# Attention layer of a graph network: the flags of destination runs are made by GpSimd behind a chunk's gathers, not by VectorE

## Chip, core and metric

One NeuronCore of a Trainium2 chip runs the whole program. The metric is the device time of one execution in microseconds (us), as the median of the runs shown. The engines are TensorE (PE in the profile, PEld its weight loads), VectorE (DVE), ScalarE (ACT), GpSimd (POOL) and SyncE (SP). Each runs its own queue in order, and they meet at semaphores.

## What is computed

A graph of 3125 nodes and 53125 edges (sorted by destination) goes through a layer norm, two graph convolutions with a residual, another layer norm, and one attention layer with 16 heads of 32 columns (4 heads of 64, each split in two, and 8 of 32). The change touches the attention layer alone:

```python
h = (x @ W).reshape(n_nodes, heads, out_ch)
alpha_s = jnp.einsum('nhc,hc->nh', h, a_src)
alpha_d = jnp.einsum('nhc,hc->nh', h, a_dst)
e = jax.nn.leaky_relu(alpha_s[src] + alpha_d[dst], negative_slope=0.2)
m = jax.ops.segment_max(e, dst, num_segments=n_nodes)
ex = jnp.exp(e - m[dst])
denom = jax.ops.segment_sum(ex, dst, num_segments=n_nodes)
a = ex / (denom[dst] + 1e-16)
out = jax.ops.segment_sum(h[src] * a[:, :, None], dst, num_segments=n_nodes)
...
x_cat = jax.nn.elu(jnp.concatenate([out1, out2], axis=-1))
return residual + x_cat @ Wu + bu
```

## The kernel before

**Stages.** The two graph convolutions run up to about 855 us and leave a table of 528 floats for each node: 512 of `h` and 16 of `alpha_s`. The attention stage then goes over 25 chunks of up to 2304 edges (128 partitions with 18 consecutive edges each). A chunk belongs to one block of 125 destination nodes. The loops are unrolled by five chunks.

**One chunk.** GpSimd fetches the 2304 rows with 18 indirect DMAs (line 1796, 128 rows each), nine for each half. A half lies in one of five slots of `ring`, so that 2.5 chunks fit. Before the first gather of a half GpSimd waits until TensorE has finished with the half five before it (`f.used`, set at the end of `denominators`, line 1630). VectorE copies the 16 `alpha_s` columns out of the rows (`run_maxima`, line 1412, tile `ash`), runs a segmented maximum over the 18 edges of each partition (line 1415) and passes the partitions' last values to TensorE and ScalarE, which turn them round. `carry` and `whole_runs` complete the maxima of runs that go over several partitions, and leave in `fl` each run's maximum at its last edge. TensorE adds `fl` into nodes (`to_nodes`, line 1604), `node_maxima` and `edge_weights` on VectorE make the exponents, ScalarE takes `exp`, and `weigh` (line 1494) multiplies the 512 columns of each gathered row by its weights, in three instructions: 3 and 6 columns of edges for the first half, 9 for the second. TensorE then sums the rows into nodes (`sums`, line 1623).

**The flags.** A run is a stretch of edges with the same destination. For the segmented maximum VectorE needs, for each chunk: `same` (is the neighbour's destination the same), `fr` (is it that of the partition's first edge), `cc`, `pen` (minus 1e30 where a run begins, the scan's penalty), two parts of `cpk` and `frp` (the same for runs over several partitions), and `lastf` (1 at a run's last edge). They come from `dwin`, the destinations, and `cb`, the block's first node, by ten small instructions: one for `dwa` in `edge_hot` (line 1379) and nine in `edge_flags` (lines 1394 to 1405).

**Order of work.** It is written out by hand. VectorE's body for chunk k (`gat_vector`) is: weigh the first half of k; the result of k-2; `run_maxima` of k+1; weigh the second half of k; `carry` of k+1; sums of k-1; `whole_runs` of k+1; rows of k-1; `edge_hot` and `edge_flags` of k+2; `node_maxima` and `edge_weights` of k+1. So the weighing of a first half (tile group 1536 and 3072 columns wide) comes just ahead of the next chunk's `run_maxima`, and that of a second half (4608 wide) just behind it. GpSimd's queue in this stage holds the gathers alone. `Chain.step` makes an instruction raise a semaphore, and the engine waits for it before its next one.

Of the kernel before, what the change touches and what calls it, by code (L numbers as in the profile page):

```python
# [94 lines left out]
def gnn(nc, x, src, dst, gw1, gb1, gw2, gb2, gamma, beta, aw1, as1, ad1, ab1, aw2, as2, ad2, ab2,  # L95
        wu, bu, out):
    ctx = ExitStack()
    with ctx:
# [1188 lines left out]
        with phase_c:  # L1287
# [62 lines left out]
            s_tb = sem("s_tb")  # L1350
            s_fl = sem("s_fl")
            s_mx = sem("s_mx")
            s_r3 = sem("s_r3")
# [21 lines left out]
            def edge_hot(dve, ch, it, u):  # L1375


                dve.wait_ge(f.rec[u], (it + 1) * 16 * NREC)
                dve.tensor_scalar(dwa[:], dwin[:, u], cb[:, u, 1:2], None, ALU.subtract)
                ch.step(dve.tensor_scalar(dwb[:], dwin[:, u, 1:TILES + 1].unsqueeze(2).to_broadcast([P, TILES, 2]),  # L1380
                                          cb[:, u, 1:2], None, ALU.subtract))
                for g in range(2):
                    q = 2 * u + g
                    dve.wait_ge(f.used, it * (2 * UNROLL) + q + 1)
                    dve.tensor_tensor(hotb[:, q % SLOTS].rearrange("p j (n t) -> p j n t", t=2),
                                      iota_h[:].rearrange("p (n t) -> p n t", t=2).unsqueeze(1).to_broadcast(
                                          [P, HALF, P // 2, 2]),
                                      dwb[:, g * HALF:(g + 1) * HALF].unsqueeze(2).to_broadcast(
                                          [P, HALF, P // 2, 2]),
                                      ALU.is_equal).then_inc(s_hb, 1)  # L1390

            def edge_flags(dve, ch):

                ch.step(dve.tensor_tensor(same[:], dwa[:, 0:TILES + 1], dwa[:, 1:TILES + 2], ALU.is_equal))
                ch.step(dve.tensor_scalar(fr[:], dwa[:, 1:TILES + 1], dwa[:, 1:2], None, ALU.is_equal))
                ch.step(dve.tensor_tensor(cc[:, 1:2], same[:, 0:1], notp0[:], ALU.mult))
                ch.step(dve.tensor_tensor(cc[:, 0:1], cc[:, 1:2], fr[:, TILES - 1:TILES], ALU.mult))
                dve.tensor_scalar(cpk[:, 1:3], cc[:].unsqueeze(2).to_broadcast([P, 2, HEADS]), -1.0, BIG,
                                  ALU.add, ALU.mult)
                dve.tensor_scalar(pen[:, :, 1:TILES],  # L1400
                                  same[:, 1:TILES].unsqueeze(1).to_broadcast([P, HEADS, TILES - 1]), -1.0, BIG,
                                  ALU.add, ALU.mult)
                dve.tensor_scalar(frp[:], fr[:], -1.0, BIG, ALU.add, ALU.mult)
                ch.step(dve.tensor_scalar(lastf[:], same[:, 1:TILES + 1], -1.0, 1.0, ALU.mult, ALU.add))
                ch.step(dve.tensor_tensor(lastf[:], lastf[:], endc[:], ALU.max))

            def run_maxima(dve, ch, it, u):

                for g in range(2):
                    q = 2 * u + g  # L1410
                    rows_wait(dve, f, it, q)
                    last = dve.tensor_copy(ash[:, :, g * HALF:(g + 1) * HALF],  # L1412
                                           ring[:, q % SLOTS].rearrange("p (j n) -> p n j", j=HALF)[:, 2 * D:ROW3])
# [125 lines left out]
            def gat_vector(dve, ch, it, u, first=0, last=0):  # L1539
# [19 lines left out]
                if last == 0:  # L1559
                    edge_hot(dve, ch, *at(it, u, 2))  # L1560
                    edge_flags(dve, ch)
                if last < 2:
# [35 lines left out]
            def to_nodes(pe, it, u, js=range(TILES)):  # L1598
                k = it * UNROLL + u
                if js[0] == 0:  # L1600
                    pe.wait_ge(f.hot, it * 2 * UNROLL + 2 * u + 2)
                    pe.wait_ge(s_fl, k + 1)
                for j in js:
# [180 lines left out]
            def pool_phase(pool):  # L1784

                n = pool.value_load(niter_i[0:1, 0:1], min_val=UNROLL, max_val=MAXCH // UNROLL)
                with pool.Fori(0, n) as it:
                    for u in range(UNROLL):
                        pool.wait_ge(f.rec[u], (it + 1) * 16 * NREC)
                        for g in range(2):  # L1790
# [3 lines left out]
                            for j in range(HALF):  # L1794
                                t = g * HALF + j
                                pool.indirect_dma_start(  # L1796
                                    ring[:, q % SLOTS, j * ROW3:(j + 1) * ROW3], None, table3,
                                    bass.IndirectOffsetOnAxis(idx[:, u, t:t + 1], 0)).then_inc(f.rows[q % SLOTS], 16)

            def rows_wait(eng, f, it, q):  # L1800
                eng.wait_ge(f.rows[q % SLOTS], (it * 2 + (q // SLOTS + 1)) * 16 * HALF)

            FIRST, LOOP = 184, 155

            with nc.Block() as block:
# [5 lines left out]
                def _(pool):  # L1811
                    pool.memset(endc[:], 0.0)  # L1812
                    pool.memset(notp0[:], 1.0)
# [7 lines left out]
                    pool.affine_select(endc[:], endc[:], pattern=[[1, TILES]], compare_op=ALU.not_equal,  # L1821
                                       fill=1.0, base=1 - CAP, channel_multiplier=TILES)
                    pool.affine_select(notp0[:], notp0[:], pattern=[[0, 1]], compare_op=ALU.not_equal,
# [4 lines left out]
                def _(dve):  # L1828
# [4 lines left out]
                    ch.step(dve.memset(mx[:], 0.0))  # L1833
                    dve.sem_inc(s_et, 1)
                    dve.sem_inc(s_nf, 1)
                    dve.sem_inc(s_dc, 1)
                    dve.wait_ge(s_c3, 2)
                    edge_hot(dve, ch, 0, 0)
                    edge_flags(dve, ch)
                    run_maxima(dve, ch, 0, 0)  # L1840
# [3 lines left out]
                    edge_hot(dve, ch, 0, 1)  # L1844
                    edge_flags(dve, ch)
                    edge_weights(dve, ch, 0)
# [74 lines left out]
```

## Time and profile before

| | |
|---|---|
| median of three runs | 1738.25 us (1729.70, 1742.03, 1738.25) |
| the profiled execution | 1733.38 us; its span from first to last instruction 1731.6 us |
| busy over the span | PE 1495.6, VectorE 1269.2, GpSimd 707.3, ScalarE 512.0 us |
| the 450 gathers | 571.1 us of GpSimd, 1269 ns each in the mean |
| chain that ended last, by engine | PE 23%, issue 9%, GpSimd 7%, VectorE 7%, DMA 3% |

The table is the whole program's; the change lies in the stretch from about 865 to 1664 us, and has to be read there. The time outside the span is 1733.38 - 1731.6 = 1.8 us. Busy time of a gather on GpSimd is the time it takes to issue it; the rows land some us later.

### The profile page before, as it was taken

To read this page: it belongs to the slowest core of one execution; us is meant where nothing else is said; L and a number is where in the kernel's file an instruction comes from. 1 tells how busy PE (TensorE), PEld (TensorE's weight loads), DVE (VectorE), ACT (ScalarE), POOL (GpSimd) and SP (SyncE) were. 2 spreads that over 40 slices of the span, in tenths; PEclk is the share of its full clock that TensorE was granted. 3 is DMA by queue.
4 is the path that set the end of the run, shared out by engine and by line. 5 is a ranking of instruction groups with operands and counts; after the bars stand their busy time and mean duration, and the time that the engine had idled before them with its cause. 6 is when DMAs were issued, how large, how long until landed. Compare 5 with 4: busy or idle time off the path is not lost.

```text
span 1731.6 us, 35656 instructions
## 1 busy us (share of the span) xinstructions
PE 1495.6 (86%) x12040; PEld 1096.2 (63%) x12040; DVE 1269.2 (73%) x2773; ACT 512.0 (30%) x1220; POOL 707.3 (41%) x777
## 2 busy tenths in 40 slices
PE   3907999999939999999328999999999999999996
PEld 2805888888838777777225666656556566566564
DVE  7658867776736777777317878878877888888874
ACT  1623443344324333333112123122212313223221
POOL 1025322332200000000076785775785677786820
PEclk9957999999969999999758999988998999999998
DMA  7000000000150111111184565664565566575631
GB/s 158 2 3 5 19 21 20 17 17 18 28 128 27 43 49 40 43 46 41 44 241 131 161 193 152 173 189 127 150 196 158 142 178 178 151 197 162 180 84 29
DMA packets 110269, 170.63 MB, mean 99 GB/s; under 512 B 54526, under 2 KB 73839, under 8 KB 110015
## 3 DMA queue, kind: packets, MB, share of 16 engines
q0 software_dynamic: 36000, 121.68, 24.9%
q1 hardware_dynamic: 74152, 47.44, 11.5%
q8 instruction: 67, 1.10, 0.3%
q14 instruction: 50, 0.41, 0.1%
HBM read 150.29 MB, written 19.21 MB: 98 GB/s over the span
## 4 chain that ended last, share of the span: by engine, by line
PE 23%; issue 9%; POOL 7%; DVE 7%; DMA 3%; ACT 1%; SPq 0%; DVEq 0%; POOLq 0%; ACTq 0%
PE bank L1623 12%; POOL ring L1796 7%; PE bank L1604 5%; PE bank L1630 3%; DMA ring<-table,idx 2%; DVE ring L1494 2%; PE bank L1615 1%; PE bank L1644 1%; DVE pre L1415 1%; PE bank L1637 1%; PE bank L1583 0%; DVE ash L1412 0%; DMA side_c<-side 0%; DVE car L1423 0%; DVE et L1474 0%
## 5 line engine op out<-in xcount | busy, mean ns | idle before, releaser
L1796 POOL DMA_INDIRECT ring<-table,idx x450 | 571.1, 1269 | 230.9 <-issue 140.9
L1623 PE MATMUL bank<-ring,hot 128*125 128x512 f32 x900 | 474.6, 650 | 4.7 <-issue 4.7
L1494 DVE TENSOR_TENSOR ring<-ring,ex 128x1536 f32<-128x1536 f32 (+2 forms) x75 | 249.6, 3356 | 19.5 <-ACT ex L1709 11.7
L823 PE MATMUL bank<-g_one,adj 125*128 125x257 bf16 x1875 | 246.3, 273 | 0.0
L1623 PEld LDWEIGHTS bank<-ring,hot 128*125 128x125 f32 x900 | 163.1, 201 | 122.0 <-issue 119.4
L823 PE MATMUL bank<-g_two,adj 125*128 125x257 bf16 x1875 | 237.2, 273 | 0.0
L808 ACT CAST adj<-bank 128x504 bf16<-128x504 f32 (+1 forms) x364 | 191.0, 535 | 76.1 <-PE bank L798 69.7
L823 PEld LDWEIGHTS bank<-g_two,adj 125*128 125x128 bf16 x1875 | 175.9, 98 | 21.2
L823 PEld LDWEIGHTS bank<-g_one,adj 125*128 125x128 bf16 x1875 | 172.1, 98 | 19.2
L798 PE MATMUL bank<-oh_d,oh_q 128*128 128x126 bf16 x1300 | 133.0, 220 | 26.4 <-DVE oh_d L186 25.6
L1812 POOL MEMSET endc<- 128x18 f32 x1 | 0.1, 114 | 381.0 <-POOLq L1259 381.0
L1716 ACT ACTIVATE neg<-bank,nabT 128x125 f32<-128x125 f32 x100 | 28.3, 366 | 410.9 <-PE bank L1637 410.9
L1604 PEld LDWEIGHTS bank<-fl,hot 128*125 128x125 f32 x900 | 121.3, 206 | 43.3 <-issue 43.3
L798 PEld LDWEIGHTS bank<-oh_d,oh_q 128*128 128x128 bf16 x1300 | 101.9, 100 | 39.4 <-DVE oh_d L186 27.7
L1604 PE MATMUL bank<-fl,hot 128*125 128x17 f32 x900 | 113.4, 267 | 1.9 <-DVE fl L1434 1.9
L186 DVE TENSOR_TENSOR oh_q<-iota_b,slots 128x3200 bf16<-128x3200 bf16 x52 | 94.7, 1821 | 27.3 <-PEq L1194 19.2
L1630 PEld LDWEIGHTS bank<-ex,hot 128*125 128x125 f32 x900 | 104.7, 189 | 13.0 <-issue 13.0
L880 POOL CAST src_v<-src_w 128x18 f32<-128x18 int32 x29 | 33.2, 1144 | 192.1 <-DMA cut<-steps_d 192.1
L1630 PE MATMUL bank<-ex,hot 128*125 128x16 f32 x900 | 103.5, 257 | 0.0
L186 DVE TENSOR_TENSOR oh_d<-iota_b,slots 128x3150 bf16<-128x3150 bf16 x52 | 94.5, 1818 | 0.0
L1690 ACT COPY hotT<-bank 128x768 bf16<-128x768 bf16 x75 | 59.9, 799 | 99.8 <-PE bank L1583 99.8
L1583 PEld LDWEIGHTS bank<-iden_b,hotb 128*128 128x128 bf16 x450 | 30.6, 104 | 61.0 <-issue 27.3
(287 smaller groups left out, 1980.3 us busy)
## 6 DMA issues: line engine op xcount, KB each, us to landing
self_h<-table SPq DMA_DIRECT2D x29, 257.8 KB
ring<-table,idx POOLq DMA_INDIRECT x450, 4.0
table<-row SPq DMA_DIRECT2D x25, 257.8 KB
parts_d<-stage SPq DMA_DIRECT2D x25, 188.0 KB
g_two<-parts_d SPq DMA_DIRECT2D x5, 842.2 KB
side_c<-side SPq DMA_DIRECT2D x29, 132.8 KB
xrow<-in_x_dram SPq DMA_DIRECT2D x27, 125.0 KB
side<-rowS SPq DMA_DIRECT2D x25, 132.8 KB
```

The source lines that it names most:

```text
L186: return dve.tensor_tensor(to.rearrange("p i (n t) -> p i n t", t=2), iota.unsqueeze(1).to_broadcast([p, count, width // 2, 2]), values.un ...
L798: last = pe.matmul(group_bank(k, g)[:, i * DW:(i + 1) * DW], oh_q[:, k.slot(1, 2), s], oh_d[:, k.slot(1, 2), s], start=True, stop=True)
L808: act.copy(adj[:, k.slot(1, 2), GROUPS[g][0]:GROUPS[g][0] + m, 0:DW], group_bank(k, g)[:, 0:m * DW].rearrange("p (i n) -> p i n", i=m)).th ...
L823: last = pe.matmul(bank[:, 0:w], adj[0:BP, k.slot(0, 2), s], G[g][:, s, lo:lo + w], start=(s == 0 and i == 0), stop=(s == NS - 1 and i == 2))
L880: ch.step(pool.tensor_copy(src_v[:], src_w[:, i]))
L1494: dve.tensor_tensor(v, v, w, ALU.mult).then_inc(s_ms, 1)
L1583: last = pe.transpose(pb4b[:, (j % 6) * P:(j % 6 + 1) * P], hotb[:, (2 * u + g) % SLOTS, j % HALF], iden_b[:])
L1604: last = pe.matmul(pb[5][0:BP, 400:401 + HEADS], hot[:, (2 * u + j // HALF) % SLOTS, j % HALF], fl[:, j], start=(j == 0), stop=(j == TILES ...
L1623: pe.matmul(pb[NUMB[u]][0:BP, :], hot[:, q, j], ring[:, q, j * ROW3:j * ROW3 + 2 * D], start=a, stop=z)
L1630: last = pe.matmul(pb[3][0:BP, 0:HEADS], hot[:, (2 * u + g) % SLOTS, j], ex[:, u, g * HALF + j], start=(g == 0 and j == 0), stop=(g == 1 a ...
L1690: act.copy(hotT[:, 6 * m:6 * m + 6], pb4b[:, 0:6 * P].rearrange("p (j n) -> p j n", j=6)).then_inc(s_oc, 1)
L1796: pool.indirect_dma_start(ring[:, q % SLOTS, j * ROW3:(j + 1) * ROW3], None, table3, bass.IndirectOffsetOnAxis(idx[:, u, t:t + 1], 0)).the ...
```

## The change

The ten flag instructions leave VectorE's queue. `edge_flags` is now a function of GpSimd's queue: it is called for each chunk behind the second nine gathers of that chunk, and ahead of the next chunk's. Equality of neighbours takes two instructions there (subtract, then compare with 0), so there are eleven; seven of them are links of a chain, with a wait for the instruction's own completion behind each. `endc` holds the complement of its former values, so that `lastf` is made by a multiplication. Before its first flag instruction GpSimd waits for `s_fl`, which `whole_runs` of the chunk before raises: the last reader of the old flags. Its last flag instruction raises `s_flag`, and VectorE's `run_maxima` waits for that at its start. `s_fl` starts at 1, so TensorE's wait for it in `to_nodes` is one higher, with the same meaning. `FIRST` and `LOOP` count VectorE's chain links.

```diff
--- before
+++ after
@@ -1349,6 +1349,8 @@
             s_ci = sem("s_ci")
             s_tb = sem("s_tb")
             s_fl = sem("s_fl")
+            s_pf = sem("s_pf")
+            s_flag = sem("s_flag")
             s_mx = sem("s_mx")
             s_r3 = sem("s_r3")
             s_bc = sem("s_bc")
@@ -1376,7 +1378,6 @@
 
 
                 dve.wait_ge(f.rec[u], (it + 1) * 16 * NREC)
-                dve.tensor_scalar(dwa[:], dwin[:, u], cb[:, u, 1:2], None, ALU.subtract)
                 ch.step(dve.tensor_scalar(dwb[:], dwin[:, u, 1:TILES + 1].unsqueeze(2).to_broadcast([P, TILES, 2]),
                                           cb[:, u, 1:2], None, ALU.subtract))
                 for g in range(2):
@@ -1389,23 +1390,30 @@
                                           [P, HALF, P // 2, 2]),
                                       ALU.is_equal).then_inc(s_hb, 1)
 
-            def edge_flags(dve, ch):
-
-                ch.step(dve.tensor_tensor(same[:], dwa[:, 0:TILES + 1], dwa[:, 1:TILES + 2], ALU.is_equal))
-                ch.step(dve.tensor_scalar(fr[:], dwa[:, 1:TILES + 1], dwa[:, 1:2], None, ALU.is_equal))
-                ch.step(dve.tensor_tensor(cc[:, 1:2], same[:, 0:1], notp0[:], ALU.mult))
-                ch.step(dve.tensor_tensor(cc[:, 0:1], cc[:, 1:2], fr[:, TILES - 1:TILES], ALU.mult))
-                dve.tensor_scalar(cpk[:, 1:3], cc[:].unsqueeze(2).to_broadcast([P, 2, HEADS]), -1.0, BIG,
+            def edge_flags(pool, it, u):
+
+                k = it * UNROLL + u
+                pool.wait_ge(s_fl, k + 1)
+                pool.sem_inc(s_gate, 1)
+                ch = Chain(pool, s_pf, k * 7, s_gate)
+                ch.step(pool.tensor_scalar(dwa[:], dwin[:, u], cb[:, u, 1:2], None, ALU.subtract))
+                ch.step(pool.tensor_tensor(same[:], dwa[:, 0:TILES + 1], dwa[:, 1:TILES + 2], ALU.subtract))
+                ch.step(pool.tensor_scalar(same[:], same[:], 0.0, None, ALU.is_equal))
+                ch.step(pool.tensor_scalar(fr[:], dwa[:, 1:TILES + 1], dwa[:, 1:2], None, ALU.is_equal))
+                ch.step(pool.tensor_tensor(cc[:, 1:2], same[:, 0:1], notp0[:], ALU.mult))
+                ch.step(pool.tensor_tensor(cc[:, 0:1], cc[:, 1:2], fr[:, TILES - 1:TILES], ALU.mult))
+                pool.tensor_scalar(cpk[:, 1:3], cc[:].unsqueeze(2).to_broadcast([P, 2, HEADS]), -1.0, BIG,
                                   ALU.add, ALU.mult)
-                dve.tensor_scalar(pen[:, :, 1:TILES],
+                pool.tensor_scalar(pen[:, :, 1:TILES],
                                   same[:, 1:TILES].unsqueeze(1).to_broadcast([P, HEADS, TILES - 1]), -1.0, BIG,
                                   ALU.add, ALU.mult)
-                dve.tensor_scalar(frp[:], fr[:], -1.0, BIG, ALU.add, ALU.mult)
-                ch.step(dve.tensor_scalar(lastf[:], same[:, 1:TILES + 1], -1.0, 1.0, ALU.mult, ALU.add))
-                ch.step(dve.tensor_tensor(lastf[:], lastf[:], endc[:], ALU.max))
+                pool.tensor_scalar(frp[:], fr[:], -1.0, BIG, ALU.add, ALU.mult)
+                ch.step(pool.tensor_tensor(lastf[:], same[:, 1:TILES + 1], endc[:], ALU.mult))
+                pool.tensor_scalar(lastf[:], lastf[:], -1.0, 1.0, ALU.mult, ALU.add).then_inc(s_flag, 1)
 
             def run_maxima(dve, ch, it, u):
 
+                dve.wait_ge(s_flag, it * UNROLL + u + 1)
                 for g in range(2):
                     q = 2 * u + g
                     rows_wait(dve, f, it, q)
@@ -1558,7 +1566,6 @@
                     node_rows(dve, ch, k - 1, (u - 1) % UNROLL)
                 if last == 0:
                     edge_hot(dve, ch, *at(it, u, 2))
-                    edge_flags(dve, ch)
                 if last < 2:
                     node_maxima(dve, ch, k + 1, (u + 1) % UNROLL)
                 if first < 2:
@@ -1599,7 +1606,7 @@
                 k = it * UNROLL + u
                 if js[0] == 0:
                     pe.wait_ge(f.hot, it * 2 * UNROLL + 2 * u + 2)
-                    pe.wait_ge(s_fl, k + 1)
+                    pe.wait_ge(s_fl, k + 2)
                 for j in js:
                     last = pe.matmul(pb[5][0:BP, 400:401 + HEADS], hot[:, (2 * u + j // HALF) % SLOTS, j % HALF],
                                      fl[:, j], start=(j == 0), stop=(j == TILES - 1))
@@ -1796,11 +1803,12 @@
                                 pool.indirect_dma_start(
                                     ring[:, q % SLOTS, j * ROW3:(j + 1) * ROW3], None, table3,
                                     bass.IndirectOffsetOnAxis(idx[:, u, t:t + 1], 0)).then_inc(f.rows[q % SLOTS], 16)
+                        edge_flags(pool, it, u)
 
             def rows_wait(eng, f, it, q):
                 eng.wait_ge(f.rows[q % SLOTS], (it * 2 + (q // SLOTS + 1)) * 16 * HALF)
 
-            FIRST, LOOP = 184, 155
+            FIRST, LOOP = 142, 125
 
             with nc.Block() as block:
                 @block.sync
@@ -1809,7 +1817,7 @@
 
                 @block.gpsimd
                 def _(pool):
-                    pool.memset(endc[:], 0.0)
+                    pool.memset(endc[:], 1.0)
                     pool.memset(notp0[:], 1.0)
                     pool.iota(iota_h[:], [[1, P]], base=0, channel_multiplier=0,
                               allow_small_or_imprecise_dtypes=True)
@@ -1819,7 +1827,7 @@
                     pool.tensor_copy(iden_b[:], ident[:]).then_inc(s_c3, 1)
                     pool.wait_ge(s_c3, 1)
                     pool.affine_select(endc[:], endc[:], pattern=[[1, TILES]], compare_op=ALU.not_equal,
-                                       fill=1.0, base=1 - CAP, channel_multiplier=TILES)
+                                       fill=0.0, base=1 - CAP, channel_multiplier=TILES)
                     pool.affine_select(notp0[:], notp0[:], pattern=[[0, 1]], compare_op=ALU.not_equal,
                                        fill=0.0, base=0, channel_multiplier=1).then_inc(s_c3, 1)
                     pool_phase(pool)
@@ -1832,17 +1840,16 @@
                     dve.memset(den[:], 0.0)
                     ch.step(dve.memset(mx[:], 0.0))
                     dve.sem_inc(s_et, 1)
+                    dve.sem_inc(s_fl, 1)
                     dve.sem_inc(s_nf, 1)
                     dve.sem_inc(s_dc, 1)
                     dve.wait_ge(s_c3, 2)
                     edge_hot(dve, ch, 0, 0)
-                    edge_flags(dve, ch)
                     run_maxima(dve, ch, 0, 0)
                     carry(dve, ch, 0)
                     whole_runs(dve, ch, 0)
                     node_maxima(dve, ch, 0, 0)
                     edge_hot(dve, ch, 0, 1)
-                    edge_flags(dve, ch)
                     edge_weights(dve, ch, 0)
 
                     def body(it, u, first=0, last=0):
```

GpSimd's queue before, from the start of the first chunk (the order of instructions; `DMA` rows are the gathers):

```order
L1792 ISA [waits rec2_0]
L1796 DMA ring<-table,idx 128x528 [waits used2]
L1796 DMA ring<-table,idx 128x528 x8
L1792 REGISTER_ALU
L1796 DMA ring<-table,idx 128x528 [waits used2]
L1796 DMA ring<-table,idx 128x528 x8
L1792 REGISTER_ALU [waits rec2_1]
```

GpSimd's queue of the changed kernel, from the second half's gathers of the first chunk to the next chunk's first gather (the register instructions between the links left out):

```order
L1803 DMA ring<-table,idx 128x528 x8
L1399 TENSOR_SCALAR dwa<-dwin,cb 128x20 [waits s_fl]
L1400 TENSOR_TENSOR same<-dwa 128x19 [waits s_pf]
...
L1405 TENSOR_SCALAR cpk<-cc 128x32 [waits s_pf]
L1407 TENSOR_SCALAR pen<-same 128x16x17
L1410 TENSOR_SCALAR frp<-fr 128x18
L1411 TENSOR_TENSOR lastf<-same,endc 128x18
...
L1412 TENSOR_SCALAR lastf<-lastf 128x18 [waits s_pf]
L1799 REGISTER_ALU [waits rec2_1]
L1803 DMA ring<-table,idx 128x528 [waits used2]
```

Eleven instructions and a wait for `s_fl` now stand between the gathers of one chunk and those of the next.

VectorE's queue before, from the end of `edge_hot` to the wait for `to_nodes`, in a chunk of the steady state:

```order
L1379 TENSOR_SCALAR dwa<-dwin,cb 128x20 [waits rec2_4]
L1380 TENSOR_SCALAR dwb<-dwin,cb 128x36
...
L1385 TENSOR_TENSOR hotb<-iota_h,dwb 128x1152 [waits used2]
L1394 TENSOR_TENSOR same<-dwa 128x19
...
L1404 TENSOR_SCALAR lastf<-same 128x18
L1405 TENSOR_TENSOR lastf<-lastf,endc 128x18 [waits dve2]
L1446 TENSOR_SCALAR hp<-cb 125x1 [waits dve2]
...
L1438 SCALAR_TENSOR_TENSOR lk<-lk 125x2x16 [waits dve2]
L1452 TENSOR_SCALAR hp<-bank 125x1 [waits s_mx,dve2]
```

The same place in the changed kernel:

```order
L1381 TENSOR_SCALAR dwb<-dwin,cb 128x36 [waits rec2_4]
L1386 TENSOR_TENSOR hotb<-iota_h,dwb 128x1152 [waits used2,dve2]
L1386 TENSOR_TENSOR hotb<-iota_h,dwb 128x1152 [waits used2]
L1454 TENSOR_SCALAR hp<-cb 125x1
...
L1446 SCALAR_TENSOR_TENSOR lk<-lk 125x2x16 [waits dve2]
L1460 TENSOR_SCALAR hp<-bank 125x1 [waits s_mx,dve2]
```

The ten flag instructions are gone, and VectorE comes to the wait for `s_mx` (the end of `to_nodes`) sooner.

VectorE's queue at `run_maxima`, between the two weighings, before:

```order
L1494 TENSOR_TENSOR ring<-ring,ex 128x6x512
L1533 TENSOR_TENSOR res<-bank,side_c 125x256 [waits free2,s_u]
L1412 COPY ash<-ring 128x16x9 [waits rows2_1]
L1412 COPY ash<-ring 128x16x9 [waits rows2_2]
L1415 SCALAR_TENSOR_TENSOR pre<-pen,ash 128x288 [waits dve2]
```

And in the changed kernel:

```order
L1502 TENSOR_TENSOR ring<-ring,ex 128x6x512
L1541 TENSOR_TENSOR res<-bank,side_c 125x256 [waits free2,s_u]
L1420 COPY ash<-ring 128x16x9 [waits rows2_1,s_flag]
L1420 COPY ash<-ring 128x16x9 [waits rows2_2]
L1423 SCALAR_TENSOR_TENSOR pre<-pen,ash 128x288 [waits dve2]
```

The first copy now waits for the flags as well as for the gathered rows; the second weighing and all the rest of the chunk are queued behind it.

## Rows read from the trace of the kernel before

**Rows 1.** the page: the profiled span

```profile
span 1731.6 us, 35656 instructions
```

**Rows 2.** windows by chunk: length, busy PE PEld DVE ACT POOL, clock, DMA, GB/s

```profile
919.90:950.40 30.50, 29.62 (x186) 17.63 (x186) 21.20 (x50) 5.75 (x9) 16.69 (x14) 0.94 0.42 116
1176.20:1210.50 34.30, 33.82 (x198) 21.70 (x197) 26.70 (x63) 8.13 (x18) 21.74 (x18) 0.85 0.58 159
1633.20:1664.00 30.80, 28.41 (x192) 19.00 (x193) 26.54 (x61) 5.63 (x15) 19.73 (x16) 0.94 0.61 170
```

**Rows 3.** timeline, VectorE and GpSimd, one chunk: start, length, engine, line; idle before, releaser

```profile
1442.14 0.46 DVE L1412 COPY ash<-ring 128x144 f32<-128x144 f32 x2
1442.25 0.99 POOL L1796 DMA_INDIRECT ring<-table,idx  x1 [2.80 <-PE bank L1630]
1443.75 4.96 DVE L1494 TENSOR_TENSOR ring<-ring,ex 128x4608 f32<-128x4608 f32 x1
1444.80 4.74 POOL L1796 DMA_INDIRECT ring<-table,idx  x1 [0.30 <-issue]
1466.68 5.03 DVE L1494 TENSOR_TENSOR ring<-ring,ex 128x1536 f32<-128x1536 f32 x2 [0.51 <-ACT ex L1709]
1466.97 2.29 POOL L1796 DMA_INDIRECT ring<-table,idx  x1 [0.30 <-issue]
1469.56 2.98 POOL L1796 DMA_INDIRECT ring<-table,idx  x1 [0.30 <-issue]
1475.34 0.32 DVE L1412 COPY ash<-ring 128x144 f32<-128x144 f32 x1 [3.10 <-DMA ring<-table,idx]
```

**Rows 4.** timeline: a gather and two waits of VectorE, other chunks

```profile
1312.75 1.00 POOL L1796 DMA_INDIRECT ring<-table,idx  x1 [9.90 <-PE bank L1630]
1334.32 0.16 DVE L1452 TENSOR_SCALAR hp<-bank 125x1 f32<-125x1 f32 x1 [4.54 <-PE bank L1604]
1460.09 0.16 DVE L1452 TENSOR_SCALAR hp<-bank 125x1 f32<-125x1 f32 x1 [0.52 <-PE bank L1604]
```

**Rows 5.** waits over the span: total, times, longest

```profile
POOL ring L1796 <- PE bank L1630: 89.7, 17, 9.9
DVE hp L1452 <- PE bank L1604: 60.9, 25, 7.5
DVE ash L1412 <- DMA ring<-table,idx: 44.3, 8, 14.4
```

**Rows 6.** timeline, VectorE: first and last flag instructions of a chunk

```profile
1455.15 0.23 DVE L1379 TENSOR_SCALAR dwa<-dwin,cb 128x20 f32<-128x20 int32 x1
1457.00 0.17 DVE L1394 TENSOR_TENSOR same<-dwa 128x19 f32<-128x19 f32 x1
1458.73 0.18 DVE L1405 TENSOR_TENSOR lastf<-lastf,endc 128x18 f32<-128x18 f32 x1
```

**Rows 7.** timeline, first graph stage, and lines by shape: small GpSimd instructions

```profile
209.37 1.82 DVE L186 TENSOR_TENSOR oh_q<-iota_b,slots 128x3200 bf16<-128x3200 bf16 x1
209.80 1.45 POOL L880 CAST src_v<-src_w 128x18 f32<-128x18 int32 x1 [6.88 <-DMA cut<-steps_d]
213.18 0.28 POOL L882 TENSOR_SCALAR third<-third 128x18 f32<-128x18 f32 x1 [0.19 <-POOL third L881]
214.57 0.23 POOL L885 TENSOR_TENSOR par<-par,src_v 128x18 f32<-128x18 f32 x1 [0.18 <-POOL par L884]
215.00 0.38 POOL L886 TENSOR_SCALAR load_d<-dst_w,cut 128x36 bf16<-128x36 int32 x1 [0.21 <-POOL par L885]
L1823 POOL TENSOR_SCALAR_AFFINE_SELECT notp<-notp 128x1 f32<-128x1 f32 x1 | 0.2, 187 | 0.0
```

**Rows 8.** timeline, VectorE: a late chunk at the lower clock

```profile
1142.01 0.28 DVE L1412 COPY ash<-ring 128x144 f32<-128x144 f32 x1 [3.26 <-DMA ring<-table,idx]
1170.87 5.03 DVE L1494 TENSOR_TENSOR ring<-ring,ex 128x1536 f32<-128x1536 f32 x2 [0.51 <-ACT ex L1709]
```

**Rows 9.** timeline, GpSimd: the last gather of the second chunk

```profile
909.19 0.94 POOL L1796 DMA_INDIRECT ring<-table,idx  x1 [0.30 <-issue]
```

## The prediction

> **What bounds the kernel now.** The change lies in the attention stage, so I read that stage chunk by chunk. The page gives the span that the sum starts from [rows 1]. The windows, cut where VectorE copies a chunk's `alpha_s` columns into `ash` (the last copy to start, where the two stand apart), give the period: 23 windows from 919.9 to 1664.0 us, so 744.1 / 23 = 32.35 us a chunk, from about 30 us where TensorE was granted most of its 2.4 GHz to 34.3 us where it spent part of the chunk at 1.2 GHz (mean 0.85) [rows 2].
>
> The waits say who is late in a period. VectorE waits for `to_nodes` on TensorE in every one of the 25 chunks, 60.9 us in all; GpSimd waits 89.7 us for a free slot; VectorE waits 44.3 us for gathered rows, in eight places [rows 5]. So TensorE and VectorE hand each other most of a period, and GpSimd is nearly as late: its mean wait is 89.7 / 25 = 3.6 us a chunk, in some chunks nothing.
>
> The timeline shows why it is so near. In the chunk of [rows 3] GpSimd begins the 18 gathers at 1442.25, just behind the copy of `ash`, and ends them at 1469.56 + 2.98 = 1472.54: 30.3 us. A gather that meets nothing takes about 0.95 us and the next follows 0.30 us later, so 18 would take 22.5 us. The rest is VectorE's weighing. A gather that starts under the 4.96 us weighing of the second half lasts 4.74 us, and the two under the weighing of the next first half (1466.68 to 1471.71) last 2.29 and 2.98 us, 3.4 us more than two free ones. The rows then land so late that VectorE waits 3.10 us for them at 1475.34. The reader should see that a GpSimd that is late runs into the next weighing, and is later still for it.
>
> **What is removed.** Ten VectorE instructions a chunk: 0.23 us for `dwa`, and nine from 1457.00 to 1458.73 + 0.18 = 1458.91 us [rows 6], together about 2.1 us. I count them at nothing. They stand just ahead of the wait for `to_nodes`, which is there in every chunk [rows 5]: 0.52 us where TensorE is fast, 4.54 us where it is slow [rows 4]. TensorE's end of `to_nodes` does not depend on them, so the wait grows by what they took. Were that cover gone, they would be worth 23 x 2.1 = 48 us.
>
> **What is added on GpSimd.** Eleven small instructions, seven with a wait for their own completion. The first graph stage has GpSimd instructions of such sizes [rows 7]. Where nothing is in their way: a tensor with a constant, 18 wide, 0.28 us; two tensors 0.23; 36 integers 0.38; an element-by-element instruction 1 wide 0.19; and 0.19 us of idle time behind a link of a chain. I take:
> - `dwa` 0.30 (20 integers, between 0.28 and 0.38); `same` 0.23 + 0.28; `fr` 0.28; two of `cc` 0.38; `cpk`, `frp` and the last `lastf` 0.28 each; the first `lastf` 0.23: 2.54 us.
> - `pen`, 272 wide, has no row. It takes no less than an 18-wide one, 0.28; and if the step from 18 to 36 elements (0.10 us) went on, 0.28 + 254 x 0.10 / 18 = 1.7 us. I take 0.5, near the lower end, since 18 integers more and a conversion to bf16 are in that step.
> - seven links at 0.19: 1.33 us; and 0.30 us from the last gather to the first flag instruction, as between gathers.
>
> That is 4.7 us a chunk, with bounds of 4.2 (`pen` 0.28, the rest a little cheaper) and 5.9 (`pen` 1.7).
>
> **The wait that is added.** GpSimd's wait for `s_fl` costs nothing: `whole_runs` of chunk k-1 lies in VectorE's body before the weighing that GpSimd meets at the end of chunk k's gathers. VectorE's wait for `s_flag` is the one that counts. Rows land 1475.34 - 1472.54 = 2.8 us after the last gather ends [rows 3]; the flags are ready 4.7 us after it, so the flags are what comes last, and behind VectorE's wait stand the scan, the second weighing, `carry`, and with them TensorE's next sums. Behind the flags on GpSimd stand the next chunk's gathers.
>
> **The sum.** GpSimd's work for a chunk becomes 0.3 + 30.3 + 4.7 = 35.3 us, more than the period of 32.35. It then never waits for a slot: the slot for the next chunk is free when TensorE ends the chunk's second half, which in [rows 3] is at 1442.25, 5.6 us after VectorE began the first-half weighing, and that weighing begins 24.5 us after the copy of `ash` (1442.14 to 1466.68). So each period starts alike: flags ready, VectorE copies and weighs the second half, GpSimd begins its gathers, both as in [rows 3], and the 30.3 us with both collisions repeat. At the lower clock the weighing begins later, 28.9 us after the copy [rows 8]; it then meets the flags in place of the last gathers. A small GpSimd instruction is held too: 1.45 us for one that began 0.43 us into a 1.82 us VectorE instruction [rows 7], ending with it. So the collision stays, at about the same price.
>
> 23 periods x (35.3 - 32.35) = 68 us. The first two chunks add: before, the last gather of the second chunk ended at 910.13 [rows 9] and its `ash` was copied at 919.9; two sets of flags (9.4 us) and the first weighing's collision (3.4) move the flags to about 923.5, so 4 us. The span becomes 1731.6 + 68 + 4 = 1803, with 1.8 us outside it **1805 us**. (The profiled execution, 1733.4, lies 0.3% below the median of the runs, 1738.25.)
>
> Bounds: with 4.2 us of flags and a collision of one piece only (2.29 - 0.95 = 1.3 in place of 3.4 us) a period is 32.7 us, with 4.2 us and 2.5 us it is 33.9; with 5.9 us of flags and a whole weighing of 5.03 us lost it is 38.1. In time: about 1746, 1773 and 1870 us.
>
> **A rule weighed.** In [rows 3] the weighing at 1443.75 begins while a gather is being issued (the one that ends 0.30 us before 1444.80) and takes its usual 4.96 us: GpSimd's work did not hold VectorE. The Trainium skill (SBUF, State Buffer; section on the two separate sides) says that VectorE and GpSimd share a port pair under an exclusive lock, and that whichever instruction starts first keeps the other out until it ends. By that rule the flag instructions would also hold a first-half weighing, by up to the longest of them, 0.5 us by my price, so 12 us over 23 chunks and 1817 us; the gather in the row does not show it, and I leave it out.
>
> **Rivals.**
> - *The flags fit into GpSimd's wait for a slot* (3.6 us in the mean, 9.90 in the chunk at 1312.75 [rows 4]) and no weighing is met that was not met before. A chunk would take GpSimd 35.3 - 3.4 = 31.9 us; only the windows of 30.50 or 30.80 us grow, by up to 1.4 us: at most 32 us, about 1750. Against it: a weighing begins 24.5 to 28.9 us after each copy, inside any 31.9 us.
> - *Not slower: VectorE is the true bound.* Its 2.1 us a chunk would come off, 1733 - 48 = 1685 us, if GpSimd could finish a chunk in the shorter period too. It decides at flags of 32.35 - 30.6 = 1.75 us; eleven instructions of 0.19 us and more, and seven gaps, are 3.4 us at the least. Against it also the wait for `to_nodes` in all 25 chunks.
> - *Dearer.* `pen` costs 1.7 us, or TensorE, idle for 5 us in each chunk, spends more of it at 1.2 GHz, so that the weighing begins after 31 us, catches the last flags, and VectorE itself ends past 36 us: 37 to 38 us a period, 1840 to 1870 us.
>
> **Chances.** GpSimd bound at 33.9 to 36.6 us a period, as forecast (1770 to 1835): 0.73. Dearer: 0.11. The flags mostly in the slack (1740 to 1770): 0.10. Not slower: 0.06. The range from 1768 to 1842 leaves out most of the last two and the upper part of the dearer case. Faster or slower by over 1% is about what a measurement of this kernel can tell from no change; that gives faster 0.03, same 0.06, slower 0.91.
>
> **What would show it.** In the profile after: no wait of GpSimd for a slot from the second chunk on; eleven GpSimd instructions of 4 to 6 us behind every eighteenth gather; VectorE's first copy of `ash` waiting for `lastf` of GpSimd in nearly every chunk, by 4 us or more; the wait for `to_nodes` longer by about 2 us; windows of about 35 us. It is wrong if GpSimd still waits for slots, if the copy waits for rows and not flags, or if the flag instructions run under the weighings at no cost.

## The result, and the profile after

The changed kernel takes 1821.87 us (median of four runs, 1819.63 to 1825.74) beside 1737.43 us for the kernel before: 1.0493 times as long, with an interval of 1.0451 to 1.0535. The prediction was 1805 us, in a range of 1768 to 1842. Here and below medians are of all runs of a kernel, while ratios and their intervals leave out runs over 1.5% longer than its fastest.

From the page of the changed kernel: the span, the chain that ended last by engine, and two of the costliest groups.

```profile
span 1820.0 us, 35992 instructions
...
POOL 32%; issue 15%; PE 4%; POOLq 1%; DVE 0%; DMA 0%; ACT 0%; SPq 0%; ACTq 0%; DVEq 0%
...
L1803 POOL DMA_INDIRECT ring<-table,idx x450 | 598.6, 1330 | 161.5 <-issue 155.5
...
L1420 DVE COPY ash<-ring 128x144 f32<-128x144 f32 x50 | 11.8, 277 | 132.2 <-POOL lastf L1412 132.0
```

The span is 1820.0 in place of 1731.6 us [rows 1]. GpSimd, 7% of the last chain before, is now 32% of it, and the gathers have no wait for a slot left among their larger releasers. The copy of `ash` on VectorE, which before waited for rows, waits 132.0 us for GpSimd's last flag instruction.

The windows of the changed kernel by chunk, cut at VectorE's first copy of `ash` (length, busy PE, PEld, DVE, ACT, POOL, granted clock, DMA, GB/s), which answer to [rows 2]:

```profile
923.04:959.71 36.67, 33.14 (x184) 19.81 (x184) 19.73 (x39) 5.60 (x8) 29.29 (x29) 0.81 0.48 134
...
1499.59:1535.37 35.78, 31.96 (x196) 19.84 (x196) 24.89 (x52) 8.15 (x17) 28.40 (x29) 0.90 0.57 153
...
1606.50:1645.45 38.95, 36.38 (x192) 24.37 (x193) 25.09 (x51) 5.67 (x15) 25.79 (x29) 0.74 0.49 137
...
1716.59:1752.09 35.50, 30.80 (x196) 19.34 (x196) 24.98 (x52) 8.15 (x17) 28.13 (x29) 0.95 0.57 153
```

23 windows from 923.04 to 1752.09 us are 829.05 / 23 = 36.05 us a chunk, against 32.35 before and 35.3 forecast. At 0.90 of the clock, at 0.95 and at 0.81 the window is nearly the same, 35.5 to 36.7 us: TensorE's pace no longer sets it. One window stands out, 38.95 us at a clock of 0.74; there TensorE was the late one, and GpSimd waited for a slot once. The whole difference is accounted for: 23 x 3.70 = 85.0 us in the periods, 923.04 - 919.90 = 3.1 us ahead of them and 0.3 us behind, 88.4 us in the span.

The waits of the changed kernel over the span, as in [rows 5]:

```profile
POOL ring L1803 <- issue: 155.5, 449, 9.7
DVE ash L1420 <- POOL lastf L1412: 132.0, 24, 26.8
DVE hp L1460 <- PE bank L1611: 101.1, 25, 10.0
```

VectorE's wait for `to_nodes` has grown from 60.9 to 101.1 us over the same 25 chunks, 1.6 us a chunk, beside the 2.1 us that were taken off VectorE.

One chunk of the changed kernel, VectorE and GpSimd (start, length, engine, line, operation; in brackets the idle time before and what ended it), which answers to [rows 3]:

```profile
1526.07 5.03 DVE L1502 TENSOR_TENSOR ring<-ring,ex 128x1536 f32<-128x1536 f32 x2 [0.51 <-ACT ex L1716]
1526.98 1.68 POOL L1803 DMA_INDIRECT ring<-table,idx  x1 [0.30 <-issue]
1528.70 2.61 POOL L1399 TENSOR_SCALAR dwa<-dwin,cb 128x20 f32<-128x20 int32 x1
1531.49 0.22 POOL L1400 TENSOR_TENSOR same<-dwa 128x19 f32<-128x19 f32 x1 [0.18 <-POOL dwa L1399]
1533.94 0.42 POOL L1407 TENSOR_SCALAR pen<-same 128x272 f32<-128x272 f32 x1
1535.12 0.22 POOL L1412 TENSOR_SCALAR lastf<-lastf 128x18 f32<-128x18 f32 x1 [0.20 <-POOL lastf L1411]
1535.37 0.47 DVE L1420 COPY ash<-ring 128x144 f32<-128x144 f32 x2 [3.94 <-POOL lastf L1412]
1535.96 1.53 POOL L1803 DMA_INDIRECT ring<-table,idx  x1 [0.62 <-issue]
1536.99 4.96 DVE L1502 TENSOR_TENSOR ring<-ring,ex 128x4608 f32<-128x4608 f32 x1
1537.79 4.97 POOL L1803 DMA_INDIRECT ring<-table,idx  x1 [0.30 <-issue]
```

The first-half weighing (1526.07 to 1531.10) holds the last gather (1.68 us) and then the first flag instruction: `dwa` takes 2.61 us and ends 0.2 us behind the weighing. The rest of the flags run freely: `pen` takes 0.42 us, and VectorE's copy of `ash` follows the last of them by 0.03 us, after a wait of 3.94 us. The next gather follows 0.62 us behind the flags and takes 1.53 us; 1.03 us after it starts the second weighing begins and holds the gather at 1537.79 for 4.97 us. Which instructions of GpSimd the first-half weighing catches differs from chunk to chunk: in 13 of the 23 it catches gathers alone.

### The profile page after: what moved, and what is told of

It reads as the page before. It is cut to its first block, busy times and chain, and to the rows that moved or that the text cites. A ratio compares the mean times of both kernels' runs of the same rounds, so it can differ in the third digit from the quotient of the medians.

```text
span 1820.0 us, 35992 instructions
## 1 busy us (share of the span) xinstructions
PE 1521.2 (84%) x12040; PEld 1103.4 (61%) x12040; DVE 1230.1 (68%) x2523; ACT 512.2 (28%) x1220; POOL 831.3 (46%) x1052
## 4 chain that ended last, share of the span: by engine, by line
POOL 32%; issue 15%; PE 4%; POOLq 1%; DVE 0%; DMA 0%; ACT 0%; SPq 0%; ACTq 0%; DVEq 0%
POOL ring L1803 27%; PE bank L1630 2%; POOL dwa L1399 1%; POOL same L1401 1%; PE bank L1637 1%; POOL fr L1402 1%; PE bank L1611 1%; POOL pen L1407 1%; PE bank L1651 1%; POOL same L1400 0%; DMA side_c<-side 0%; POOL lastf L1411 0%; POOL frp L1410 0%; POOL cc L1403 0%; POOL cc L1404 0%
## 5 line engine op out<-in xcount | busy, mean ns | idle before, releaser
L1803 POOL DMA_INDIRECT ring<-table,idx x450 | 598.6, 1330 | 161.5 <-issue 155.5
L1630 PE MATMUL bank<-ring,hot 128*125 128x512 f32 x900 | 495.0, 675 | 7.9 <-DVE ring L1502 7.9
L1630 PEld LDWEIGHTS bank<-ring,hot 128*125 128x125 f32 x900 | 172.4, 212 | 141.5 <-issue 130.1
L1597 PE MATMUL bank<-ident,cpk 128*16 128x128 f32 x75 | 16.3, 341 | 113.0 <-DVE cpk L1426 113.0
L1420 DVE COPY ash<-ring 128x144 f32<-128x144 f32 x50 | 11.8, 277 | 132.2 <-POOL lastf L1412 132.0
```

The lines of the kernel that those rows point to most:

```text
L1630: pe.matmul(pb[NUMB[u]][0:BP, :], hot[:, q, j], ring[:, q, j * ROW3:j * ROW3 + 2 * D], start=a, stop=z)
L1803: pool.indirect_dma_start(ring[:, q % SLOTS, j * ROW3:(j + 1) * ROW3], None, table3, bass.IndirectOffsetOnAxis(idx[:, u, t:t + 1], 0)).the ...
```

## The experiments

**Flags between the two halves.** The same work for GpSimd, but off the end of the chunk:

```diff
 for g in range(2):
     q = 2 * u + g
+    if g == 1:
+        edge_flags(pool, it, u)
     pool.wait_ge(f.used, it * (2 * UNROLL) + q + 1)
...
-edge_flags(pool, it, u)
```

> The changed kernel with one move: GpSimd makes a chunk's flags between its first nine and its second nine gathers, not behind all 18. Nothing is left out. Theory A (GpSimd's whole work for a chunk, gathers with their collisions plus flags, is the period): the work is the same, VectorE now waits for rows again, 2.8 us behind the last gather, but the period stays at 35 to 36 us: 1800 to 1830 us. Theory B (what costs is that the flags become ready after the rows, so that VectorE waits longer; GpSimd has slack for the work itself): the flags are ready long before the rows, so the time falls back to that of before or a little above, 1738 to 1755 us.

Measured: 1821.36 us, 1.0531 of before (1.0470 to 1.0593), the same as the changed kernel. Waits over the span of this kernel:

```profile
DVE ash L1420 <- DMA ring<-table,idx: 121.8, 21, 16.2
POOL ring L1805 <- PE bank L1637: 16.7, 4, 4.7
```

VectorE now waits for rows and not for flags, in 21 places, and the time is the same. Theory B falls: it is not the wait for `s_flag` that costs, but GpSimd's work.

**No flags in the chunks.** Flags of the first chunk only, and no wait for any in the chunks behind it (the result is then not that of the layer):

```diff
+pool.wait_ge(f.rec[0], 16 * NREC)
+edge_flags(pool, 0, 0)
 with pool.Fori(0, n) as it:
...
-        edge_flags(pool, it, u)
 def run_maxima(dve, ch, it, u):
-    dve.wait_ge(s_flag, it * UNROLL + u + 1)
```

> The changed kernel with the flags made once, for the first chunk, and used for all (so the maxima are taken over the wrong runs; the work of every other instruction is the same). Neither engine makes flags, and run_maxima does not wait for any. Theory A: GpSimd's work is that of before, and VectorE's 2.1 us a chunk are worth nothing because it waits for to_nodes: 1725 to 1740 us, periods of 32.4 us. Rival C (VectorE's own work counts, the removed instructions are a gain that GpSimd's lateness hid): 48 us less than before, about 1690 us.

Measured: 1739.99 us, 1.0038 of before (1.0002 to 1.0073). Waits over the span:

```profile
DVE hp L1459 <- PE bank L1610: 119.9, 25, 10.2
POOL ring L1804 <- PE bank L1636: 117.2, 16, 12.3
```

GpSimd waits for slots again (117.2 us), and VectorE, relieved of ten instructions a chunk and with nothing in exchange, waits 119.9 us for `to_nodes` in place of 60.9. Taking the flags off VectorE is worth nothing here; rival C falls.

**Five of the eleven on GpSimd.** `dwa`, `same`, `fr` and `cc` on VectorE as before, the rest behind the gathers:

```diff
 def edge_flags(pool, it, u):
     pool.wait_ge(s_fl, k + 1)
+    pool.wait_ge(s_pf, k + 1)
     pool.sem_inc(s_gate, 1)
-    ch = Chain(pool, s_pf, k * 7, s_gate)
-    ch.step(pool.tensor_scalar(dwa[:], dwin[:, u], cb[:, u, 1:2], None, ALU.subtract))
...
-    ch.step(pool.tensor_tensor(cc[:, 0:1], cc[:, 1:2], fr[:, TILES - 1:TILES], ALU.mult))
     pool.tensor_scalar(cpk[:, 1:3], cc[:].unsqueeze(2).to_broadcast([P, 2, HEADS]), -1.0, BIG,
```

> Half a dose: dwa, same, fr and cc stay on VectorE as before; GpSimd makes only cpk, pen, frp and lastf (five instructions, one wait of its own) behind a chunk's gathers. In the changed kernel these five take 1.7 us of the 4.4. Theory A: every microsecond of GpSimd's chunk is a microsecond of the period, 36.05 - 2.7 = 33.3 us, 23 x 2.7 = 63 us less than the changed kernel: about 1758 us (1748 to 1770). Theory B: the flags are ready 1.7 us behind the last gather, before the rows land (2.8 us), so nobody waits for them: 1738 us as before.

Measured: 1761.60 us, 1.0188 of before (1.0128 to 1.0248), where theory A said 1758 and theory B 1738. Who waits, over the span of its profiled execution (1783.1 us):

```profile
DVE ash L1425 <- POOL lastf L1417: 49.7, 15, 22.7
POOL ring L1809 <- PE bank L1643: 49.3, 9, 9.3
```

A part of the flags costs a part of the loss, and GpSimd sits between the two kernels, with slots to wait for in nine places.

**Weights of the weighing in PSUM.** To take away the collisions and leave the flags where they are, the weighing must not read two tensors from SBUF:

```diff
+exb = pb[3][:, 0:TILES * HEADS].rearrange("p (j h) -> p j h", j=TILES)
-act.activation(ex[:, u], et[:], ACT.Exp).then_inc(s_ex, 1)
+act.activation(exb, et[:], ACT.Exp).then_inc(s_ex, 1)
+act.activation(ex[:, u], et[:], ACT.Exp).then_inc(s_es, 1)
-w = ex[:, u, g * HALF + a:g * HALF + z].unsqueeze(3).to_broadcast([P, z - a, HEADS, HW])
+w = exb[:, g * HALF + a:g * HALF + z].unsqueeze(3).to_broadcast([P, z - a, HEADS, HW])
...
 sums(pe, u, 0, range(8, 9))
-denominators(pe, k, u, 0)
...
+                    if i == 0:
+                        if last < 2:
+                            pe.wait_ge(s_fl, k + 3)
+                        denominators(pe, k, u, 0)
```

The denominators leave bank 3, where the weights now lie, for bank 5, and so have to wait for `whole_runs`, which reads that bank.

> The changed kernel, but the weighing reads its weights from a PSUM bank, so that each of its instructions reads one tensor from SBUF and not two. (ScalarE writes the weights twice, once there and once to SBUF for TensorE; the denominators move to another bank, and those of the first half are summed a little later; a ring slot is freed by the sums themselves.) Nothing is left out. Theory A with collisions: gathers and flags are no longer held under the weighings, GpSimd's chunk is 22.5 + 0.5 + 4.4 + 1.1 = 28.5 us, less than TensorE's and VectorE's 30 to 34: 1690 to 1740 us. If the collisions were not what holds GpSimd, or come from VectorE's write: 1810 to 1830 us.

Measured: 1859.49 us, 1.0743 of before (1.0672 to 1.0814): slower still, and neither theory's number. The timeline of one chunk says why:

```profile
1447.28 4.95 DVE L1505 TENSOR_TENSOR ring<-ring,bank 128x4608 f32<-128x4608 f32 x1
1448.21 0.95 POOL L1814 DMA_INDIRECT ring<-table,idx  x1 [0.30 <-issue]
1449.46 0.95 POOL L1814 DMA_INDIRECT ring<-table,idx  x1 [0.30 <-issue]
1470.35 0.16 DVE L1463 TENSOR_SCALAR hp<-bank 125x1 f32<-125x1 f32 x1 [9.31 <-PE bank L1615]
1480.81 1.05 POOL L1814 DMA_INDIRECT ring<-table,idx  x1 [10.06 <-PE bank L1634]
```

The collision is gone: gathers under the weighing of 1447.28 take 0.95 us. GpSimd is so far ahead that it waits 10.06 us for a slot. But the denominators that I had moved, with their wait for `whole_runs`, now stand just ahead of `to_nodes`, and VectorE waits 9.31 us for that, 216.6 us over the span in place of 101.1; the mean granted clock fell to 0.862. So the time of this run is no test of the flags. That the move of the denominators is what cost it is read from these waits; the next run, which leaves TensorE's order alone, bears it out.

**The same with TensorE's order kept.** The weights go to bank 6, whose edge sums VectorE has read by then and which TensorE writes again only behind the weighings; nothing moves on TensorE:

```diff
+exb = pb[6][:, 0:TILES * HEADS].rearrange("p (j h) -> p j h", j=TILES)
...
 def denominators(pe, k, u, g):
     if g == 0:
         pe.wait_ge(s_dc, k + 1)
+        pe.wait_ge(s_es, k + 1)
```

> The changed kernel, weights for the weighing again in PSUM, now in the bank whose edge sums VectorE has just read (bank 6), so that TensorE's order stays as it was; ScalarE writes the weights twice (PSUM, then SBUF for TensorE's denominators). Nothing is left out. In the run before this one the gathers under a weighing took 0.95 us and the flags 4.4 us in every chunk, but TensorE's moved denominators set the time. Theory A with collisions: GpSimd's chunk is 28.5 us, below TensorE's and VectorE's pace, so the whole loss of the change comes back: 1690 to 1740 us. Rival D (the flags cost their 4.4 us wherever the gathers stand, since VectorE waits for them at the end of each chunk): still over 1780 us.

Measured: 1718.60 us, 0.9904 of before (0.9868 to 0.9940). One chunk of its profiled execution (1731.6 us):

```profile
1426.87 5.02 DVE L1504 TENSOR_TENSOR ring<-ring,bank 128x1536 f32<-128x1536 f32 x2 [0.48 <-ACT bank L1719]
1428.41 0.42 POOL L1409 TENSOR_SCALAR pen<-same 128x272 f32<-128x272 f32 x1
1429.59 0.21 POOL L1414 TENSOR_SCALAR lastf<-lastf 128x18 f32<-128x18 f32 x1 [0.20 <-POOL lastf L1413]
1432.14 0.46 DVE L1422 COPY ash<-ring 128x144 f32<-128x144 f32 x2
1432.28 1.06 POOL L1807 DMA_INDIRECT ring<-table,idx  x1 [2.48 <-PE bank L1640]
1433.75 4.95 DVE L1504 TENSOR_TENSOR ring<-ring,bank 128x4608 f32<-128x4608 f32 x1
1434.89 0.95 POOL L1807 DMA_INDIRECT ring<-table,idx  x1 [0.30 <-issue]
```

Eight of the eleven flag instructions run under the first-half weighing, and each takes its free time (`pen` 0.42 us); VectorE's copy at 1432.14 waits for nothing; GpSimd waits 2.48 us for a slot, and a gather under the second weighing takes 0.95 us. Over the span GpSimd waits for slots in 24 places, and VectorE for flags in two, both in the first chunks. The flags are all still on GpSimd, and the loss of 84 us is gone, with more besides. Rival D falls, and the collisions are shown to be what leaves GpSimd no room for the flags.

The same edit on the kernel before:

> The kernel before, with the same edit (weights for the weighing in bank 6), flags on VectorE. GpSimd's chunk falls from 26.9 or 30.3 us to about 23 us, so VectorE's waits for gathered rows (six in the steady chunks, 3.2 us each, 19 us) go: 1700 to 1735 us; if TensorE gives it back by a lower granted clock, 1738 us. Beside the run with the flags on GpSimd and the same edit it tells what VectorE's 2.1 us a chunk are worth where GpSimd is not the bound: theory A says within 10 us of each other, rival C says that one is 48 us below this.

Measured: 1702.67 us, 0.9814 of before (0.9773 to 0.9856). VectorE waits for gathered rows twice, in the first chunks, and never in the steady ones. This is faster than both kernels of the case.

**What is left of the flags' price.** Without collisions the flags on GpSimd still cost 16 us, more than the 10 us that theory A allowed. One kernel more, in which VectorE makes the former ten flag instructions into spare tiles, and both repeated beside it:

```diff
+dve.tensor_scalar(z_dwa[:], dwin[:, u], cb[:, u, 1:2], None, ALU.subtract)
+spare_flags(dve, ch)
```

> The changed kernel with the weights in bank 6, and VectorE also makes the ten flag instructions of the kernel before, into spare tiles that nobody reads. GpSimd makes the flags that are used. With the flags on GpSimd and bank 6 the time was 0.990 of before, with the flags on VectorE and bank 6 0.981: 16 us apart, the wrong way for a gain. If the flags on GpSimd cost those 16 us (their place in its queue, or GpSimd's work beside VectorE's), this stays at 0.990 (1718 us). If it is VectorE being relieved that lowers TensorE's granted clock (TensorE waits differently), the spare work brings back 0.981 (1703 us). If VectorE's 2.1 us a chunk count, it is 48 us above the run with bank 6 and flags on GpSimd.

> The changed kernel with the weights in bank 6, once more beside the run with spare flags: 0.990 of before, 1718 us.

> The kernel before with the weights in bank 6, once more beside the two: 0.981 of before, 1703 us.

Measured: with spare work 1713.93 us, 0.9883 (0.9840 to 0.9927); without it 1714.65 us, 0.9889 (0.9837 to 0.9941); flags on VectorE 1700.22 us, 0.9811 (0.9766 to 0.9856). Ten instructions a chunk more on VectorE change nothing that can be measured. The 14 us belong to the flags on GpSimd. Windows of the two bank-6 kernels, first with the flags on GpSimd, then on VectorE:

```profile
1107.05:1136.95 29.90, 29.18 (x198) 19.01 (x197) 25.24 (x52) 8.68 (x19) 20.77 (x30) 1.00 0.66 182
1136.95:1171.29 34.34, 33.70 (x197) 21.58 (x196) 24.82 (x53) 8.32 (x19) 21.69 (x29) 0.85 0.57 158
1171.29:1202.52 31.23, 30.64 (x198) 19.49 (x197) 24.58 (x53) 8.44 (x19) 21.00 (x29) 0.95 0.64 175
```

```profile
1129.82:1159.57 29.75, 28.99 (x198) 18.84 (x197) 26.66 (x63) 8.50 (x19) 17.91 (x18) 1.00 0.67 183
1159.57:1193.84 34.27, 33.84 (x198) 21.68 (x197) 26.17 (x63) 8.48 (x19) 17.91 (x18) 0.85 0.58 159
```

In both, most chunks take about 29.8, 31.2 or 34.3 us, with a mean clock of 1.00, 0.95 or 0.85. The first has six windows of 34.3 to 34.4 us in its profile, the second one. At like clocks the two kernels take like times: 1708.90 us at a mean of 0.926 with the flags on GpSimd, 1706.18 at 0.925 with them on VectorE. So the 14 us are chunks in which TensorE was granted 1.2 in place of 2.4 GHz for longer. What on GpSimd brings that about I have not found.

## Why the prediction was right, and where it missed

**GpSimd becomes the bound: right.** The period does not follow TensorE's clock, the chain is GpSimd's, and moving the flags within its queue changes nothing.

**What is removed is worth nothing: right**, shown twice: without flags on either engine 1.0038 of before, and with VectorE's ten instructions put back as spare work 0.9883 beside 0.9889.

**The price of the flags: 4.7 us forecast; 4.42 us measured** where nothing holds them, from the last gather's end to the last flag's (13 of the 23 periods). `pen`, the unknown, took 0.42 us against my 0.5; two-constant instructions 0.22 against 0.28; and the first flag followed the last gather by 0.04 us, not 0.30.

**The gap ahead of the gathers: the term that was mis-sized.** "0.3 + 30.3 + 4.7" took 0.30 us between the last flag and the next gather, as between two gathers. It is 0.62 to 0.65 us, and about 1.07 where the loop goes round. The mean over 23 periods is 0.94 us of gap (a single wait for a slot, 6.02 us, is 0.23 of it), 29.52 of gathers and 5.59 of flags: 36.05 against 35.3. Of the 0.75 us that were missing a period, 0.41 are the gap itself and 0.23 the one wait for a slot; times 23 they are 9.4 and 5.4 us of the 17 by which the time was missed.

This divides the time by what GpSimd was doing. What the later start does can be seen against VectorE: 7.4 us after the copy of `ash` three gathers are done in [rows 3] (1444.80 + 4.74), but in the chunk above only two (1537.79 + 4.97), and two in 22 of the 23 periods. The forecast took the gathers of [rows 3] as they stood; in truth one gather with its gap, 0.95 + 0.30 us, moved behind the second weighing, and the cheaper flags made good a part of it. This is read from the rows; no run takes the gap away by itself.

The first gather itself takes 1.51 to 1.53 us in nine of the 23 periods. That is a third collision, which the prediction did not have: VectorE's scan reads `pen` and `ash` from SBUF.

```profile
1246.15 1.05 POOL L1803 DMA_INDIRECT ring<-table,idx  x1 [0.63 <-issue]
1246.18 0.76 DVE L1423 TENSOR_TENSOR_SCAN pre<-pen,ash 128x288 f32<-128x288 f32 x1
...
1535.87 0.76 DVE L1423 TENSOR_TENSOR_SCAN pre<-pen,ash 128x288 f32<-128x288 f32 x1
```

In all nine the scan begins about 0.1 us ahead of the gather, as at 1535.87; where the two begin together or the gather is first, as at 1246.15, it takes 1.05 us, and so do all 25 gathers behind the flags in the run with flags between the halves, where no scan is near. It costs nothing here, since the second weighing then holds the second gather, which ends 7.4 to 7.5 us behind the copy either way.

**The collision: right in sum, differently divided.** In the sum both stand at the gathers. The gathers took 0.8 us less than 30.3 and the flags 0.9 more than 4.7, since the first-half weighing caught flags in 9 of the 23 periods. In the third chunk it caught two of them:

```profile
951.84 5.03 DVE L1502 TENSOR_TENSOR ring<-ring,ex 128x1536 f32<-128x1536 f32 x2 [0.51 <-ACT ex L1716]
951.97 1.76 POOL L1401 TENSOR_SCALAR same<-same 128x19 f32<-128x19 f32 x1 [0.20 <-POOL same L1400]
953.94 3.12 POOL L1402 TENSOR_SCALAR fr<-dwa 128x18 f32<-128x18 f32 x1 [0.21 <-POOL same L1401]
```

`same` and `fr`, 0.28 and 0.33 us when free, take 1.76 and 3.12 us under the two parts of that weighing; the flags of that chunk took 8.85 us in all.

**No slot is waited for: missed once.** In the window of 38.95 us TensorE was slow enough that GpSimd waited 6.02 us; that comes near the dearer rival, in one chunk of 23, though the weighing there began 0.67 us behind the last flag and caught none. (The 5.6 us from a first-half weighing to the free slot are 5.4 in the trace, 1436.86 to 1442.25; nothing hangs on it.) The copy's wait for flags, forecast at 4 us or more, was 2.84 to 3.94 us in 8 of 24 places.

**The first chunks: 4 us forecast, 3.1 measured.** The copy came at 923.04 against 923.5; the forecast's own terms, 910.13 + 9.4 + 3.4, add up to 922.9.

**The rule that was weighed.** The weighings were not held by GpSimd, and the 12 us that I left out did not come. The weighing at 1536.99, in the chunk shown above, begins 1.03 us into a gather and takes its usual 4.96 us. Under a flag instruction weighings seldom begin; the clearest case is in the run with five flags on GpSimd:

```profile
1564.70 0.22 POOL L1413 TENSOR_SCALAR frp<-fr 128x18 f32<-128x18 f32 x1
1564.87 5.06 DVE L1507 TENSOR_TENSOR ring<-ring,ex 128x1536 f32<-128x1536 f32 x2 [0.51 <-ACT ex L1722]
```

It follows ScalarE by the usual 0.51 us and takes 5.06 us beside 5.03. `frp` had only 0.05 us to go, so for the flags this is thin evidence; for the gathers there are many such rows. So of the lock that the prediction cites one direction shows here: GpSimd's work is held by a weighing that began first. The bank-6 runs bear that one out: with one tensor read from SBUF and the weights from PSUM, the weighing lasts as long as before (4.95 us) and no longer holds GpSimd. The Trainium skill (SBUF, State Buffer; section on the two separate sides) names VectorE instructions with two SBUF inputs among those that contend with GpSimd's.

**The rivals.** "The flags fit into GpSimd's wait for a slot" is what the bank-6 run shows once the collisions are taken away, and not what the change met. "VectorE is the true bound" falls by the run without flags.

## What to carry to other kernels

An engine that looks 41% busy can have no room in the stage that counts: read its queue over one period, with what other engines do to it in that period. Before work is moved to GpSimd, look at how long its instructions take under VectorE's long ones; where they are held, changing what VectorE reads can be worth more than the move. Here the weights of a multiplication read from a PSUM bank that lay idle just then made both kernels faster, 0.981 of before with the flags where they were.

## What was not expected

The same VectorE multiplication, reading its small operand from PSUM and not from SBUF, took the same time (4.95 us for 128x4608) and took GpSimd's gathers from 1269 to 990 ns in the mean. A gather that follows a flag instruction starts 0.63 us behind it, not 0.30, and even VectorE's 0.76 us scan holds it, from 1.05 to 1.52 us. And with GpSimd out of the way, flags on GpSimd cost 14 us more than on VectorE through chunks at a lower granted clock, with no wait that I found to explain it; this stays open.
